# A new order of work on five engines in a windowed-attention and two-expert kernel

**Profile.** The page is one execution under the profiler, slowest core; times in us unless marked ns, Lnnn a source line. Parts: engine busy times, 40 slices in busy tenths (PEclk is TensorE's granted clock), DMA queues, the critical chain, the costliest instruction groups (busy, mean ns, idle before and its releaser), DMA issues.

```text
span 1154.0 us, 39247 instructions
## 1 busy us (share of the span) xinstructions
PE 1050.4 (91%) x16886; PEld 597.6 (52%) x16886; DVE 875.0 (76%) x1355; ACT 748.4 (65%) x1218; POOL 463.1 (40%) x509
## 2 busy tenths in 40 slices
PE   4798899999999999999999999999999999988857
PEld 3455555555555555555555544555555555554312
DVE  4567678878777777787777877778887787787874
ACT  1688577767776767677766666777776677665410
POOL 1013443444344334434434443443434434443550
PEclk9999999999999999999999999999999999999878
DMA  6016467878777668877776787677778876747885
GB/s 188 2 39 138 106 148 173 202 184 193 177 168 170 171 166 192 194 172 170 181 168 166 187 187 181 155 177 180 177 176 193 195 172 164 171 112 178 190 179 130
DMA packets 48872, 189.61 MB, mean 164 GB/s; under 512 B 10494, under 2 KB 10750, under 8 KB 32572
## 3 DMA queue, kind: packets, MB, share of 16 engines
q1 hardware_dynamic: 48700, 187.10, 68.3%
HBM read 151.15 MB, written 18.87 MB: 147 GB/s over the span
## 4 chain that ended last, share of the span: by engine, by line
PE 59%; DVE 19%; POOL 7%; DMA 6%; issue 6%; ACT 2%; SPq 0%; POOLq 0%; DVEq 0%; ACTq 0%
PE bank L568 8%; PE bank L689 8%; PE bank L585 8%; PE bank L546 5%; PE bank L559 5%; DMA gz<-gates_dram 5%; DVE Ls L1827 5%; PE bank L602 4%; PE bank L609 4%; DVE probs L1728 3%; DVE mx L1721 3%; PE bank L621 3%; PE bank L516 3%; POOL vr L1527 3%; PE bank L630 2%
## 5 line engine op out<-in xcount | busy, mean ns | idle before, releaser
L689 PE MATMUL bank<-gz,wex 64*64 64x512 f32 x2048 | 259.4, 612 | 9.0 <-DVE gz L1743 9.0
L1536 POOL TENSOR_TENSOR gz<-gz,tt 128x1024 f32<-128x1024 f32 x94 | 229.2, 2440 | 63.9 <-DMA gz<-gates_dram 63.9
L1117 ACT ACTIVATE pt<-bank 128x512 f32<-128x512 f32 x256 | 151.7, 593 | 119.7 <-PE bank L585 118.8
L1728 DVE TENSOR_TENSOR probs<-bank,mx 128x1024 f32<-128x1024 f32 x128 | 156.7, 1224 | 94.7 <-PE bank L585 91.6
L1743 DVE TENSOR_TENSOR gz<-gz,tt 128x1024 f32<-128x1024 f32 x156 | 196.9, 1280 | 5.0 <-DMA gz<-gates_dram 5.0
L1497 POOL TENSOR_TENSOR tt<-prj,xs 128x512 f32<-128x512 f32 x64 | 82.4, 1308 | 291.3 <-ACT prj L1134 291.3
L1721 DVE TENSOR_REDUCE mx<-bank 128x16 f32<-128x1024 f32 x128 | 156.0, 1219 | 34.4 <-PE bank L568 33.5
L585 PE MATMUL bank<-cst,probs 128*128 128x128 f32 x1024 | 165.7, 285 | 3.0 <-ACT pt L1117 2.5
L585 PEld LDWEIGHTS bank<-cst,probs 128*128 128x128 f32 x1024 | 111.7, 141 | 87.8 <-issue 67.5
L568 PE MATMUL bank<-km,qs 32*64 32x128 f32 x4096 | 143.8, 275 | 4.8 <-issue 4.8
L689 PEld LDWEIGHTS bank<-gz,wex 64*64 64x64 f32 x2048 | 74.2, 135 | 125.6 <-issue 104.2
(11 more groups left out here) (122 smaller groups left out, 1480.0 us busy)
## 6 DMA issues: line engine op xcount, KB each, us to landing
gz<-gates_dram SPq DMA_DIRECT2D x250, 512.0 KB, 8.7
xs<-in_x SPq DMA_DIRECT2D x32, 512.0 KB, 9.0
tx<-tt SPq DMA_DIRECT2D x128, 128.0 KB, 2.8
out<-ob SPq DMA_DIRECT2D x128, 128.0 KB, 9.9
gz<-in_rel SPq DMA_DIRECT2D x1, 2048.0 KB, 9.5
gates_dram<-gt_rs SPq DMA_DIRECT2D x32, 64.0 KB
cst<-in_consts SPq DMA_DIRECT2D x1, 359.0 KB, 3.0
tt<-in_weights SPq DMA_DIRECT2D x4, 64.0 KB, 5.0
```

Of the source, the lines that this page charges most:

```text
L689: last = mm(bank[64 * x:64 * x + 64, Y_BANK + a, :], wex[64 * a:64 * a + 64, e, :], gz[64 * a:64 * a + 64, s.pair(e)[1], e % 2, x * CH:(x ...
L1117: af(pt[g % 2][:, u % 2, :, :, :, :].rearrange("p j h x q -> p (j h x q)"), bank[:, PT_BANK, :], ACT.Copy).then_inc(pt_ready, 1)
L1536: tt_(gz[:, k, e % 2, :], gz[:, k, e % 2, :], tt[s.buf(4)][:, :], op=ALU.mult).then_inc(z_pool, 1)
L1728: tt_(probs[g % 2][:, :, :, :].rearrange("p h w (m k) -> p (h w m) k", k=N), two_banks(S_BANK).rearrange("p (c k) -> p c k", k=N), mx[g % ...
```

**Timings so far.**

| what | before |
|---|---|
| time, median of 3 | 1153.35 us |
| span of the profiled execution | 1154.0 us |
| TensorE busy | 1050.4 us (91%) |
| VectorE busy | 875.0 us (76%) |
| ScalarE busy | 748.4 us (65%) |
| GpSimd busy | 463.1 us (40%) |
| TensorE waiting for the shift or issue ahead of the bias product | 32.7 us |
| granted clock, 1096 to 1125 us | 0.77 |

**Task.**

```python
x = x + attention(ln_c(x))          # x: 4 x 64 channels x 128 x 128, f32; windows of 8 x 8, 4 heads of 16
t = tokens(x)
t = t + moe(ln_t(t))                # 8 experts of 64 x 64, the best 2 by softmax of the router
# attention, for each window:
q, k, v = xh @ w_qkv.T              # split by head
attn = softmax(q @ k.T * scale + bias[rel_index])
out = (attn @ v) @ w_proj.T + b_proj
# moe:
p = softmax(x @ router_w + router_b); top_p, top_i = top_k(p, 2); top_p /= sum(top_p)
out = sum over the two of top_p * (x @ expert_w[i] + expert_b[i])
```

**Change tried.** Every engine's list is written anew, the lists of the first and last strips included; the loops run over fewer strips and are cut at another place. Two calls are split: `biases` holds the bias product that `scores` began with, so that the wait for q and k no longer stands ahead of it, and `move_gates` becomes `move_scaled_gates`, `move_late_gates` and `move_gates`. In the loop GpSimd places the gates ahead of both its early gated products, and VectorE has the third shift after the first normalisation and the second pick between the first row maximum and its shift. No operation is added or left out, and no buffer changes. The core of the diff, with the loops and the end of VectorE's list:

```diff
...
+            for c in range(8, 31):
+                write_gates(strips[c - 5])
+                spread_gates(strips[c - 6], 3)
+                swap_tokens(strips[c - 6])
                 spread_gates(strips[c - 5], 0)
+                store(strips[c - 7])
+                load(strips[c])
                 spread_gates(strips[c - 5], 1)
                 spread_gates(strips[c - 5], 2)
-                load(strips[c])
-                spread_gates(strips[c - 5], 3)
-                store(strips[c - 7])
-                write_gates(strips[c - 4])
-                swap_tokens(strips[c - 5])
-
-
+
...
-            def scores(s, g):
-
-                if g == 0:
-                    pe.wait_ge(q_ready, s.count(1, 1))
-                    pe.wait_ge(k_ready, s.count(2, 2))
-                    if s.c == 0:
-                        pe.wait_ge(bias_ready, 1)
+            def biases(s, g):
+
+                if s.c == 0 and g == 0:
+                    pe.wait_ge(bias_ready, 1)
                 wait(pe, shift_done, s.count(GROUPS, g))
                 for hp in range(2):
                     mm(bank[:, S_BANK + hp, :], tile_id[:, :],
                        bias_hl[:, 2 * hp:2 * hp + 2, :].rearrange("p h k -> p (h k)").unsqueeze(1).broadcast_to(
                            [P, 4, 2 * N]), start=True, stop=False, skip_group_check=True)
 
+            def scores(s, g):
+
+                if g == 0:
+                    pe.wait_ge(q_ready, s.count(1, 1))
+                    pe.wait_ge(k_ready, s.count(2, 2))
                 a = g // 2
...
-            for c in range(7, 32):
-                transposes(strips[c - 3], 2)
-                project(strips[c - 4])
-                experts(strips[c - 7], 5)
-                experts(strips[c - 7], 6)
-                queries(strips[c - 2])
-                transposes(strips[c - 3], 3)
-                experts(strips[c - 7], 7)
-                channel_sums(strips[c - 1])
-                values(strips[c - 3], 0)
-                values(strips[c - 3], 1)
-                router(strips[c - 4])
-                denominators(strips[c - 3], 0)
-                transposes(strips[c - 3], 4)
-                transpose_logits(strips[c - 4])
-                experts(strips[c - 6], 0)
-                keys(strips[c - 2])
-                experts(strips[c - 6], 1)
-                experts(strips[c - 6], 2)
-                experts(strips[c - 6], 3)
-                scores(strips[c - 2], 0)
-                values(strips[c - 3], 2)
-                values(strips[c - 3], 3)
-                transposes(strips[c - 3], 5)
-                denominators(strips[c - 3], 1)
-                experts(strips[c - 6], 4)
-                transposes(strips[c - 3], 6)
-                scores(strips[c - 2], 1)
-                values(strips[c - 3], 4)
-                values(strips[c - 3], 5)
-                transposes(strips[c - 3], 7)
-                spread_std(strips[c - 1])
-                denominators(strips[c - 3], 2)
-                expert_bias_rows(strips[c - 6])
-                transposes(strips[c - 2], 0)
-                scores(strips[c - 2], 2)
-                transpose_gates(strips[c - 4])
-                transposes(strips[c - 2], 1)
-                values(strips[c - 3], 6)
-                values(strips[c - 3], 7)
-                denominators(strips[c - 3], 3)
-                value_rows(strips[c - 2])
-                scores(strips[c - 2], 3)
+            for c in range(9, 31):
+                transposes(strips[c - 4], 2)
+                biases(strips[c - 4], 3)
+                scores(strips[c - 4], 3)
+                project(strips[c - 5])
+                experts(strips[c - 8], 5)
+                experts(strips[c - 8], 6)
+                queries(strips[c - 3])
+                experts(strips[c - 8], 7)
+                transposes(strips[c - 4], 3)
+                values(strips[c - 4], 0)
+                values(strips[c - 4], 1)
+                channel_sums(strips[c - 2])
+                router(strips[c - 5])
+                denominators(strips[c - 4], 0)
+                transposes(strips[c - 4], 4)
+                transpose_logits(strips[c - 5])
+                experts(strips[c - 7], 0)
+                keys(strips[c - 3])
+                experts(strips[c - 7], 1)
+                values(strips[c - 4], 2)
+                values(strips[c - 4], 3)
+                denominators(strips[c - 4], 1)
+                biases(strips[c - 3], 0)
+                transposes(strips[c - 4], 5)
+                scores(strips[c - 3], 0)
+                experts(strips[c - 7], 2)
+                experts(strips[c - 7], 3)
+                experts(strips[c - 7], 4)
+                transposes(strips[c - 4], 6)
+                biases(strips[c - 3], 1)
+                scores(strips[c - 3], 1)
+                transposes(strips[c - 4], 7)
+                values(strips[c - 4], 4)
+                values(strips[c - 4], 5)
+                denominators(strips[c - 4], 2)
+                transposes(strips[c - 3], 0)
+                expert_bias_rows(strips[c - 7])
+                spread_std(strips[c - 2])
+                biases(strips[c - 3], 2)
+                scores(strips[c - 3], 2)
+                transpose_gates(strips[c - 5])
+                transposes(strips[c - 3], 1)
+                values(strips[c - 4], 6)
+                values(strips[c - 4], 7)
+                denominators(strips[c - 4], 3)
+                value_rows(strips[c - 3])
+
...
-            def move_gates(s):
+            def move_scaled_gates(s):
 
                 act.wait_ge(gt_full, s.count(1, 1))
                 wait(act, gates_written, s.count(16, 16, lag=2))
                 af(gt_rs[s.buf(2)][96:P, :], bank[96:P, PRE, :], ACT.Copy).then_inc(gsb_ready, 1)
-                if s.c == STRIPS - 1:
-
-                    act.wait_ge(gsb_ready, s.count(2, 1))
-                    af(gt_rs[s.buf(2)][64:96, :], bank[96:P, PRE, :], ACT.Copy).then_inc(late_ready, 1)
+
+            def move_late_gates(s):
+
+                act.wait_ge(gsb_ready, s.count(2, 1))
+                af(gt_rs[s.buf(2)][64:96, :], bank[96:P, PRE, :], ACT.Copy).then_inc(late_ready, 1)
+
+            def move_gates(s):
+
+                act.wait_ge(gt_full, s.count(1, 1))
                 wait(act, eb_done, s.count(1, 1, lag=2))
...
+            for c in range(6, 31):
+                move_pt(strips[c - 4], 3)
+                square_mean(strips[c - 2])
+                move_logits(strips[c - 5])
+                log_sums(strips[c - 4], 0)
+                inverse_sums(strips[c - 4], 0)
+                move_pt(strips[c - 4], 4)
+                log_token_var(strips[c - 5])
+                token_std(strips[c - 5])
+                move_k(strips[c - 3], 0)
+                move_k(strips[c - 3], 1)
+                log_sums(strips[c - 4], 1)
+                log_var(strips[c - 2])
+                inverse_std(strips[c - 2])
+                signed_std(strips[c - 2])
+                move_pt(strips[c - 4], 5)
+                exps(strips[c - 4], 3)
+                inverse_sums(strips[c - 4], 1)
+                delta_exp(strips[c - 5])
...
-            for c in range(7, 32):
-                residual(strips[c - 4], 0)
-                residual(strips[c - 4], 1)
-                gated(strips[c - 6], 7)
-                token_statistics(strips[c - 4])
-                gated(strips[c - 5], 1)
-                place_gates(strips[c - 4])
-                gated(strips[c - 5], 4)
-            gated(strips[-6], 7)
+            for c in range(8, 31):
+                residual(strips[c - 5], 0)
+                residual(strips[c - 5], 1)
+                gated(strips[c - 7], 7)
+                token_statistics(strips[c - 5])
+                place_gates(strips[c - 5])
+                gated(strips[c - 6], 1)
+                gated(strips[c - 6], 4)
...
+            for c in range(9, 31):
+                gated(strips[c - 7], 3)
+                gated(strips[c - 7], 5)
+                finish(strips[c - 8])
+                row_max(strips[c - 4], 3)
+                variance(strips[c - 2])
+                gated(strips[c - 7], 6)
+                guard_variance(strips[c - 2])
+                move_logits(strips[c - 5])
+                normalise(strips[c - 4], 0)
+                shift(strips[c - 4], 3)
+                logits(strips[c - 5])
+                top_one(strips[c - 5])
+                pick_one(strips[c - 5])
+                top_two(strips[c - 5])
+                row_max(strips[c - 3], 0)
+                pick_two(strips[c - 5])
+                shift(strips[c - 3], 0)
+                gates(strips[c - 5])
+                split_std(strips[c - 2])
+                normalise(strips[c - 4], 1)
+                row_max(strips[c - 3], 1)
+                shift(strips[c - 3], 1)
+                scale_x(strips[c - 2])
+                normalise(strips[c - 4], 2)
+                row_max(strips[c - 3], 2)
+                shift(strips[c - 3], 2)
```

(131 more changed lines are left out.)

990 lines of the change are left out of this document (586 added, 404 removed).

**Effect.** The kernel now needs 5.2% less time.

The kernel after takes 1095.72 us (median of 4), against 1154.71 us of the kernel before beside it: a ratio of 0.948, 95% interval 0.942 to 0.953. The forecast was 1128 us, so the direction was right and the size less than half of what came.

The account below looks back on a forecast made before the run. TensorE was taken to bound the loop; 1153 less 18 us in the loop, 5 at the end and 3 at the start summed to 1127 us. The stated prediction was 1128 us, 1113 to 1146.

Parts of the forecast that it names:

- TensorE bounds the loop, with 1.7 us idle a strip, and 1.05 us of it stands ahead of bias products: TensorE's loop, 115 to 981 us: two waits a strip, for group 0's shift and for k's move, are what the change can remove.
- The wait hangs on the router's chain: Wait for the shift: VectorE's logits product, 1.95 us beside GpSimd's gated product, 0.28 alone, should shrink by about 1.65 us.
- the pick's 0.95 us: VectorE's second pick, now between row maximum and shift: three small operations, estimated to add about 0.95 us to the chain.
- the 0.35 us a strip that the forecast kept: TensorE's waits ahead of bias products in the loop: of 1.05 us a strip, about 0.35 were to stay.
- 26 strips give about 18 us: The loop's gain: 1.05 us of waits a strip falling to about 0.35, over 26 strips, about 18 us.
- the term: The forecast's gain for the loop, about 18 us over 26 strips.
- 3 us at the start, 5 us at the end: Start: bias products fill the wait for q, 3 us. End: gated product made ahead of the last router chain, 5 us.
- The strongest way to the other side: GpSimd's two gated products slow VectorE's: Loop: back-to-back GpSimd products slow VectorE's and come late, pick costs TensorE 25 us; 1160 us; slower by over 0.3%: 0.09.

**Why the prediction was wrong: right waits, but a strip was worth 2.0 us, not 0.7.**

The forecast was 1128 us (1113 to 1146); the kernel after took 1095.7 us, against 1154.7.

**The main cause.** In the loop TensorE has work for nearly the whole time, and the new order takes 2.0 us off each strip (33.2 to 31.2 us from start to start), 43 to 49 of the 59 us by the mark one takes. It takes away what TensorE waited for ahead of the scores (1.2 us a strip with one move of GpSimd and one of VectorE alone, by the median time of each call, which leaves out the few strips with a late instruction fetch), some 0.6 us come from TensorE's own order, and the transfers that SyncE starts are set so that the gain is not lost again to TensorE's instruction fetches or to a late input: the gaps where such a fetch came late are 14.6 us now for 12.6 before. Putting the two calls of GpSimd back alone costs 24 us. With the lists of TensorE and ScalarE and three moves of GpSimd and VectorE taken over, the kernel still took 1170.9 us, slower than before; with SyncE's new loop order added it took 1117.7 us. That one order is worth 53 us there.

**"TensorE bounds the loop, with 1.7 us idle a strip, and 1.05 us of it stands ahead of bias products".** Right in kind, too small in size. The time of the idle column is a lower bound: TensorE's idle time fell by 36 us and its busy time, for the same 16,886 matmuls, by 24. From start to start, the waits ahead of the scores were about 1.4 us a strip (0.9 for the shift, by what the strip lost when that wait went, and 0.5 for k). The sum also gives 1127 us where the forecast says 1128, which changes nothing.

**"The wait hangs on the router's chain; the product of logits and inverse deviations takes 1.95 us because a product of GpSimd runs beside it, and will shrink by 1.65".** Right: it takes 0.29 us now, and putting the two calls of GpSimd back in the kernel after made it 2.19 us (median) and the kernel 1119.5 us, 24 us slower. The Trainium skill's page "GPSIMD Engine Reference" says that GpSimd shares its SBUF interfaces with VectorE and that instructions of VectorE with two SBUF inputs contend with it; the trace agrees, 0.29 us alone and 1.95 us beside it.

**What the sum left out of that chain.** The same happened a step earlier, the other way round: GpSimd's second step of the token statistics took 1.17 us beside VectorE's first gated product and takes 0.22 us without it. ScalarE's move of k stands behind that step's result. With that product moved in the kernel before, the wait for k of 0.5 us was gone. The chain lost 2.6 us and not 1.65, against the pick's 0.95 us (the forecast's estimate; no run measured it), and so next to nothing was left of the 0.35 us a strip that the forecast kept: the waits ahead of the bias products fell from 27.4 to 1.4 us in the loop.

**"26 strips give about 18 us".** This is the step that failed: the forecast put the loop at 0.7 us a strip, 18 us in all, and the runs showed 2.0 us a strip, 43 to 49 us. It is wrong in two ways. Taken alone the mechanism gives nothing: the kernel before with GpSimd's two calls swapped had the wait for the shift down from 16.1 to 0.7 us, and took 1157.8 us, a ratio of 0.998 (0.995 to 1.001). With VectorE's first gated product moved as well it took 1154.2 us. In the quiet strip (the median time of each call, added up) they were 0.9 and 1.2 us shorter, but in the mean strip no more than 0.1. The gaps at every 256th instruction of TensorE, where the next block of instructions had not come in, grew from 12.6 to 28.6 and 25.6 us. The distance between mean and quiet strip grew by 27 and 28 us over the stretch read, and 16 and 13 of them are these gaps; in the second kernel TensorE also waited 9.0 us for a normalisation that now stood behind the moved product, and the rest is open. So the removed wait had in part been time in which the next block of instructions came in. The Trainium skill's page "Runtime: NRT & Kernel Launch", section on instruction fetch mechanics, says that an engine's instructions come in blocks of 256 by a DMA queue of its own and that this is mostly hidden; the block size agrees with the trace (134 fetches for 34,389 records). "Mostly hidden" agrees by the count, 13 gaps at some 106 blocks in the loop of the kernel before and 33 at 104 in the worst; the gaps that stay cost 12.6 and 54.4 us. And in the whole new order the gain is more than twice the term, since the gaps of late fetches stay about as they were (14.6 us for 12.6) and the order brings more than the waits: the quiet strip went from 32.56 to 30.72 us, 1.84 us. Of that, 1.2 us are the removed waits, as the two moves alone gave them; the other 0.6 us come from TensorE's own order. With TensorE's and ScalarE's new loops, the second pick and the load moved added to those two, the strip by the median of each instruction fell from 31.4 to 30.9 us; it is 30.8 in the kernel after. In the new order the transitions from call to call add up to less, and the strip needs three, not four, steps of 0.52 us from a wide product to one of another shape. This last is read from the traces; no run isolates the transitions.

**Where late fetches come from.** In five of the traces (the kernels before and after, the one with GpSimd's swap alone, and those with the new lists and SyncE's old and new order) there are 84 gaps at the 256ths. Ahead of 82 of them the 16 DMA engines were busy on data for nearly all of the 2 us before the fetch started, and TensorE went on 2.3 to 3.1 us after that start. A late fetch alone makes no gap: of 23 fetches in the kernel before that started over 5 us late, 8 led to one. Changing the order of the data transfers alone moved these gaps from 54.4 to 9.6 us. Two smaller changes meant to do the same (a store later, a product of TensorE later) moved them by 3 and 5 us only. That the transfers decide is shown; by what step a fetch is held behind them is not.

**"3 us at the start, 5 us at the end".** The start gave 0.5 to 4.4 us, by which product of the fifth strip is taken as the mark, and no run isolates it. The last four strips and the end gave 7 to 14 us: the 9.0 us wait for a gated product is gone, and the granted clock in the last 85 us is higher (the lowest stretch of the windows read was 0.77 before, 0.88 after). No run separates the new end lists from the loop there; from the same product of the twenty-eighth strip to the end, the kernel with new loops and old end lists took 222.9 us, against 228.4 before and 214.8 after, so some 8 of the 14 us are likely theirs.

**"The strongest way to the other side: GpSimd's two gated products slow VectorE's".** It did not come: VectorE's gated products took 196.9 us in all before and 195.0 us after. The real danger stood elsewhere. The kernel after with SyncE's old loop order took 1233.2 us: in a strip of its trace ScalarE waited 5.4 us for x and TensorE 4.3 us behind it, and the granted clock fell from 1.00 to 0.54, near the lower of its two levels, for the next 5 us.

**What to carry to other kernels.**

A wait that the profile shows can hide another that takes its place: when TensorE runs through many short instructions, look at whether its next block of instructions has landed, and give the transfers a pause there, before counting a removed wait as a gain. Where one list is reordered, follow the lists that feed it (here SyncE's), since the same swap was worth 20 to 24 us in one surrounding and nothing in another. Read the length of a loop pass from start to start, and treat TensorE's idle time as a lower bound of its waits.

**What the runs showed of the hardware.**

- TensorE's gaps without a semaphore stand at every 256th instruction, where a fetch of 16,384 bytes had not landed; a fetch took 1.2 us in the mean, and at each of the 150 gaps in the eleven traces TensorE went on 2.3 to 3.1 us after a fetch's start. In the loop such gaps were 0.4 to 2.7 us long and added up to 7.7 to 54.4 us in the kernels without a wait for x.
- In the kernel before, a product of 16 elements per partition on GpSimd took 1.17 us for 0.22 while VectorE multiplied two SBUF tiles beside it, and one of 128 elements on VectorE took 1.95 us for 0.29 while GpSimd did.
- Behind a wait of TensorE of 4.3 us (the kernel after with SyncE's old loop order), the granted clock was 0.54 over the next 5 us and 0.78 over the 5 us after, where the stretches before had 1.00, and its short calls took about twice their time.
